# Second layer of a fused two-layer kernel: turns three units later, second LoRA factor's gating around the last downs, kernel split in units 48 to 51, rank projection ahead of the convolution

### Which function is being tuned?

```python
# layer 0: x = x + down(silu(gate(mix(x))) * up(mix(x))), mix: a per-sample 32x32 matrix
# layer 1, with x of 64 x 32 x 512:
out = conv1d(x, weight, 9 taps, padding 4, 4 groups)        # along the 512
z = out + (c @ c_weight.T)[:, :, None] + bias[None, :, None]
base_out = z @ kernel + bias
A_eff = einsum('bn,nri->bri', gate, lora_A)                 # 16 factors, 8 groups, rank 32
B_eff = einsum('bn,nor->bor', gate, lora_B)
delta = B_eff @ (A_eff @ z)  +  lora_B_shared @ (lora_A_shared @ z)
x = x + base_out + delta
```

### Which lines change?

The turns, splits, convolutions, contexts and turns back of the second layer start three steps later (TURN_AT 48 to 51); the rank projection and linear start two steps later (AX_AT 57 to 59, LIN_AT 58 to 60). The first factor's gating goes from steps 45 to 48 to steps 48 to 51. The second factor's gating goes from steps 50 and 51 to step 56: its first half stands ahead of that step's downs, its second half behind them. The kernel's four splits go from steps 52, 54, 55 and 56 to 48, 49, 50 and 51 on ScalarE, each a step later on GpSimd, so their loads and buffers are placed anew. Within a step the rank projection now stands ahead of the convolution. The low half of the shared second factor is made in four parts instead of one, and ScalarE adds the context behind its other work of a step rather than ahead of it.

```diff
--- before.py
+++ after.py
@@ -36,15 +36,16 @@
 POOLED = 2
 
 
-LORA_A_AT, LORA_B_AT = UNITS - 11, UNITS - 6
-TURN_AT = UNITS - 8
+LORA_A_AT, LORA_B_AT = UNITS - 8, UNITS
+KERNEL_AT = UNITS - 8
+TURN_AT = UNITS - 5
 SPLIT_AT = TURN_AT + 1
 CONV_AT = TURN_AT + 2
 CTX_AT = TURN_AT + 3
 BACK_AT = TURN_AT + 4
-KERNEL_AT = (UNITS - 4, UNITS - 2, UNITS - 1, UNITS)
-AX_AT = UNITS + 1
-LIN_AT = UNITS + 2
+SHARED_AT = UNITS + 2
+AX_AT = UNITS + 3
+LIN_AT = UNITS + 4
 STEPS = LIN_AT + TB * H // P + 1
 
 
@@ -70,14 +71,14 @@
     out = []
     if 0 <= v - LORA_A_AT < PH:
         out.append((("lora_a", v - LORA_A_AT), "dve2"))
-    if 0 <= v - LORA_B_AT < 2:
-        out.append((("lora_b", v - LORA_B_AT), "dve2"))
+    if v == LORA_B_AT:
+        out.append((("lora_b", 1), "dve2"))
     if 0 <= v - LIN_AT < TB * C:
         out.append((("lin", *divmod(v - LIN_AT, C)), "dve2"))
+    if v >= AX_AT and (v - AX_AT) % C == 0 and (v - AX_AT) // C < TB:
+        out.append((("ax", (v - AX_AT) // C), "dve2"))
     if 0 <= v - CONV_AT < NQ:
         out.append((("conv", v - CONV_AT), "act2"))
-    if v >= AX_AT and (v - AX_AT) % C == 0 and (v - AX_AT) // C < TB:
-        out.append((("ax", (v - AX_AT) // C), "dve2"))
     return out
 
 
@@ -110,6 +111,8 @@
     codes(3 * AHEAD)
     for u in range(STEPS):
         tb, it = divmod(u, IT)
+        if u == LORA_B_AT:
+            add("dve2", "lora_b", 0)
         for g in range(G):
             prep = u + AHEAD < IT
             if u < UNITS:
@@ -208,7 +211,7 @@
         terms = load[:, 4096:5120].rearrange("p (n o k) -> p n o k", n=4, k=KX)
 
         def k_f(k):
-            return load[:, 0:512] if k == 0 else load[:, 1536 + 512 * k:2048 + 512 * k]
+            return load[:, (0, 512, 1536, 4608)[k]:(0, 512, 1536, 4608)[k] + 512]
         la_f = load[:, 2048:4096].rearrange("p (k n) -> p k n", k=4)
         lb_f = la_f
         shb_f = load[64:96, 1024:1536]
@@ -216,9 +219,9 @@
 
 
         ar = wgu[:, 0:3072].rearrange("p (h k t r) -> p h k t r", h=2, k=PH, t=TB)
-        cin = wgu[:, 3072:5152].rearrange("p (s h b m) -> p s h b m", s=2, h=2, b=QB)
-        kr = wgu[:, 5152:9248].rearrange("p (h k c m) -> p h k c m", h=2, k=PH, c=C)
-        br = wd[0:96, 0:4096].rearrange("p (t h c m) -> p h t c m", h=2, t=TB, c=C)
+        cin = wgu[:, 7168:9248].rearrange("p (s h b m) -> p s h b m", s=2, h=2, b=QB)
+        kr = wgu[:, 3072:7168].rearrange("p (h k c m) -> p h k c m", h=2, k=PH, c=C)
+        br = wd[0:96, 2048:6144].rearrange("p (t h c m) -> p h t c m", h=2, t=TB, c=C)
         turned = load[:, 4096:4608]
         couts = (load[:, 512:1024], load[:, 4608:5120])
         backs = (load[:, 1536:2048], load[:, 3584:4096])
@@ -358,14 +361,13 @@
             sp.wait_ge(filled, place[("mix", TB - 1, G - 1)] + 1)
             sp.dma_start(la_f, lora_a).then_inc(la_in, 16)
             sp.dma_start(k_f(0), k_raw[:, 0:512]).then_inc(k_in, 16)
+            for k in range(1, PH):
+                sp.dma_start(k_f(k), k_raw[:, 512 * k:512 * (k + 1)]).then_inc(k_rest_in[k - 1], 16)
             sp.dma_start(shb_f, shared[64:96, 0:H]).then_inc(shared_in, 16)
             sp.wait_ge(agg_ready, TB)
             sp.dma_start(sha_f.rearrange("p k r -> p (k r)"), shared[:, H:]).then_inc(shared_in, 16)
             is_filled(sp, "lora_a", PH - 1)
             sp.dma_start(lb_f, lora_b).then_inc(lb_in, 16)
-            is_filled(sp, "lora_b", 1)
-            for k in range(1, PH):
-                sp.dma_start(k_f(k), k_raw[:, 512 * k:512 * (k + 1)]).then_inc(k_rest_in[k - 1], 16)
             for n in range(TB * C):
                 tb, c = divmod(n, C)
                 is_freed(sp, "lin", tb, c)
@@ -498,8 +500,7 @@
                 if c == 0:
                     is_freed(pe, "ax", tb)
                     is_freed(pe, "lora_b", tb // 2)
-                    if tb == 0:
-                        pe.wait_ge(sh_b_lo, 1)
+                    pe.wait_ge(sh_b_lo, tb + 1)
                 for n, (w, x) in enumerate(THREE):
                     last = pe.matmul(t, br[:, w, tb, c, :], axr(tb)[:, x, :], start=False, stop=(n == 2))
                 last.then_inc(filled, 1)
@@ -680,31 +681,31 @@
             def kernel_hi(k):
                 act.wait_ge(k_rest_in[k - 1] if k else k_in, 16)
                 if k == 0:
-                    is_filled(act, "up", UNITS - 5, G - 1)
+                    is_filled(act, "up", UNITS - 8, G - 1)
                 act.activation(kr[:, 0, k].rearrange("p c m -> p (c m)"), k_f(k), ACT.Copy).then_inc(k_hi, 1)
 
             def second_layer_first(v):
 
                 if at_step(v, LORA_A_AT + 1, PH):
                     lora_a_hi(v - LORA_A_AT - 1)
-                if at_step(v, LORA_B_AT + 1, 2):
-                    lora_b_hi(v - LORA_B_AT - 1)
                 if ax_step(v - 1) is not None:
                     lora_down_hi(ax_step(v - 1))
+
+            def second_layer_last(v):
+
+                if v == LORA_B_AT + 1:
+                    lora_b_hi(1)
+                if at_step(v, SPLIT_AT, NQ):
+                    turned_hi(v - SPLIT_AT)
                 if at_step(v, CTX_AT, NQ):
                     add_ctx(v - CTX_AT)
-
-            def second_layer_last(v):
-
-                if at_step(v, SPLIT_AT, NQ):
-                    turned_hi(v - SPLIT_AT)
-                if v in KERNEL_AT:
-                    kernel_hi(KERNEL_AT.index(v))
+                if at_step(v, KERNEL_AT, PH):
+                    kernel_hi(v - KERNEL_AT)
                 if v == LORA_A_AT + 1:
                     act.wait_ge(shared_in, 32)
                     act.activation(ar[:, 0, :, :, 64:96], sha_f.unsqueeze(2).to_broadcast([P, PH, TB, R]),
                                    ACT.Copy).then_inc(sh_hi, 1)
-                if v == LORA_B_AT + 4:
+                if v == SHARED_AT:
                     act.activation(br[64:96, 0, :, :, :].rearrange("p t c m -> p t (c m)"),
                                    shb_f.unsqueeze(1).to_broadcast([R, TB, H]), ACT.Copy).then_inc(sh_hi, 1)
                 if at_step(v, BACK_AT, NQ):
@@ -742,6 +743,8 @@
                     first_group(u, 0)
                 if 1 <= u <= UNITS:
                     silu(u - 1)
+                if u == LORA_B_AT + 1:
+                    lora_b_hi(0)
                 if u < UNITS:
                     first_group(u, 1)
                 if LAG <= u < UNITS + LAG:
@@ -857,11 +860,11 @@
                     add_down(u - LAG, 1)
                 if u == LORA_A_AT + 2:
                     shared_a_lo()
-                if u - 1 in KERNEL_AT:
-                    kernel_lo(KERNEL_AT.index(u - 1))
+                if at_step(u, KERNEL_AT + 1, PH):
+                    kernel_lo(u - KERNEL_AT - 1)
                 if u in (UNITS, UNITS + 1):
                     pool.wait_ge(added, (u - LAG + 1) * POOLED)
-                    pool.wait_ge(k_lo, PH - 1 if u == UNITS else PH)
+                    pool.wait_ge(k_lo, PH)
                     lora_pads(u - UNITS)
 
 
@@ -963,11 +966,10 @@
                                              br[0:64, 0, tb, :, :].rearrange("p c m -> p (c m)"), ALU.subtract)
                 last.then_inc(freed["dve2"], 1)
 
-            def shared_b_lo():
+            def shared_b_lo(tb):
                 dve.wait_ge(sh_hi, 2)
-                dve.tensor_tensor(br[64:96, 1, :, :, :].rearrange("p t c m -> p t (c m)"),
-                                  shb_f.unsqueeze(1).to_broadcast([R, TB, H]),
-                                  br[64:96, 0, :, :, :].rearrange("p t c m -> p t (c m)"),
+                dve.tensor_tensor(br[64:96, 1, tb, :, :].rearrange("p c m -> p (c m)"), shb_f,
+                                  br[64:96, 0, tb, :, :].rearrange("p c m -> p (c m)"),
                                   ALU.subtract).then_inc(sh_b_lo, 1)
 
             def lora_down_lo(tb):
@@ -995,19 +997,21 @@
 
                 if at_step(v, LORA_A_AT + 1, PH):
                     lora_a_lo(v - LORA_A_AT - 1)
-                if at_step(v, LORA_B_AT + 1, 2):
-                    lora_b_lo(v - LORA_B_AT - 1)
+                if v == LORA_B_AT + 1:
+                    lora_b_lo(0)
                 if ax_step(v - 1) is not None:
                     lora_down_lo(ax_step(v - 1))
 
             def second_layer_last(v):
 
+                if v == LORA_B_AT + 1:
+                    lora_b_lo(1)
                 if at_step(v, TURN_AT, NQ):
                     turn(v - TURN_AT)
                 if at_step(v, CTX_AT, NQ):
                     turn_back(v - CTX_AT)
-                if v == UNITS:
-                    shared_b_lo()
+                if at_step(v, SHARED_AT, TB):
+                    shared_b_lo(v - SHARED_AT)
                 if at_step(v, LIN_AT, TB * C):
                     finish(*divmod(v - LIN_AT, C))
                 if at_step(v, BACK_AT, NQ):
@@ -1075,7 +1079,7 @@
                     add_down(u - LAG, 3)
                 if u == LORA_A_AT - 2:
                     select_gates()
```

(2 more changed lines are left out.)

### What did one profiled run look like?

How to read it: one execution, slowest core, us unless ns; L and a number is a source line. 1 busy time by engine, 2 the same in 40 slices (tenths; PEclk the granted TensorE clock), 3 DMA queues, 4 the chain that set the end, 5 groups by cost and what they waited for, 6 DMA issues and landing times. The chain is left out here.

```text
span 490.7 us, 6750 instructions
## 1 busy us (share of the span) xinstructions
PE 463.7 (95%) x2037; PEld 370.7 (76%) x2037; DVE 391.3 (80%) x594; ACT 285.3 (58%) x533; POOL 340.6 (69%) x276
## 2 busy tenths in 40 slices
PE   4799999999999999999999999999999789999997
PEld 3668888878887888887788887876677567777775
DVE  3499999989999899999988999895699776262431
ACT  4567687657666766666766656655568744243210
POOL 1877897669999878999977998885478893110000
PEclk9999999999999999999999999999999979999999
DMA  8464553340000002000002000020100001011112
GB/s 324 154 214 131 166 174 102 162 171 2 1 1 1 1 1 87 0 2 0 0 3 87 33 0 1 1 86 1 65 2 0 1 1 43 22 44 43 65 43 86
DMA packets 11172, 28.45 MB, mean 58 GB/s; under 512 B 1248, under 2 KB 1504, under 8 KB 9856
## 3 DMA queue, kind: packets, MB, share of 16 engines
q1 hardware_dynamic: 10992, 27.76, 16.1%
q10 hardware_dynamic: 144, 0.26, 0.2%
HBM read 23.82 MB, written 4.19 MB: 57 GB/s over the span
## 5 line engine op out<-in xcount | busy, mean ns | idle before, releaser
L899 DVE SCALAR_TENSOR_TENSOR acc<-psum,kc,acc 128x512 f32<-128x512 f32 x336 | 235.6, 744 | 17.8 <-PE psum L422 16.0
L422 PE MATMUL psum<-mixed,wgu 128*128 128x512 f32 x896 | 246.6, 393 | 2.5 <-DVE wd L961 2.5
L422 PEld LDWEIGHTS psum<-mixed,wgu 128*128 128x128 f32 x896 | 166.1, 188 | 39.8 <-DVE wd L961 3.3
L434 PE MATMUL psum<-hid,wd 128*128 128x512 f32 x448 | 140.1, 397 | 9.8 <-POOL hid L799 9.1
L811 POOL TENSOR_TENSOR resid<-resid,part 128x512 f32<-128x512 f32 x112 | 145.0, 1294 | 2.1 <-ACT part L599 2.0
L587 ACT ACTIVATE acc<-psum,kc 128x512 f32<-128x512 f32 x112 | 77.0, 687 | 67.4 <-PE psum L422 57.1
L793 POOL TENSOR_TENSOR acc<-acc 128x512 f32<-128x512 f32 x56 | 73.9, 1320 | 53.5 <-ACT acc L577 52.2
L434 PEld LDWEIGHTS psum<-hid,wd 128*128 128x128 f32 x448 | 84.2, 190 | 31.7 <-issue 7.3
L910 DVE SCALAR_TENSOR_TENSOR resid<-psum,kc,resid 128x512 f32<-128x512 f32 x112 | 83.0, 743 | 0.0
L599 ACT ACTIVATE part<-psum,kc 128x512 f32<-128x512 f32 x112 | 76.6, 684 | 2.3 <-PE psum L434 2.3
L799 POOL TENSOR_TENSOR hid<-acc,hid 128x512 fp32r<-128x512 f32 x56 | 72.6, 1296 | 0.7 <-ACT hid L592 0.7
(11 more groups left out here) (102 smaller groups left out, 323.8 us busy)
## 6 DMA issues: line engine op xcount, KB each, us to landing
load<-codes SPq DMA_DIRECT2D x22, 256.0 KB, 3.3
resid<-codes SPq DMA_DIRECT2D x20, 256.0 KB, 3.2
load<-x_rows SPq DMA_DIRECT2D x4, 1024.0 KB, 6.0
resid<-x_phase SPq DMA_DIRECT2D x4, 1024.0 KB, 4.8
out<-part SPq DMA_DIRECT2D x16, 256.0 KB, 2.0
load<-lora_a SPq DMA_DIRECT2D x1, 1024.0 KB, 4.8
load<-k_raw SPq DMA_DIRECT2D x4, 256.0 KB, 3.6
load<-lora_b SPq DMA_DIRECT2D x1, 1024.0 KB, 4.8
```

Of the source, the lines that this page charges most:

```text
L422: last = pe.matmul(t, wgu_v[:, it, kind, g, :], mixed_v[:, tb % 2, half, g, :], start=(half == 0), stop=(half == 1))
L434: last = pe.matmul(t, wd_v[:, it, c, :], hid[:, u % HBUF, half, :], start=(half == 0), stop=(half == 1))
L899: dve.scalar_tensor_tensor(a, bank(name, u, g), sgu[:, u % IT, kind, g:g + 1], a, ALU.mult, ALU.add).then_inc(freed["dve"], 1)
```

### What were the times without the change?

| | |
|---|---|
| time, median of 3 runs | 492.47 us (492.19 to 492.5) |
| profiled execution, its own time | 492.53 us |
| span of the profiled execution | 490.7 us |
| mean granted TensorE clock | 0.993 |
| busy: TensorE, VectorE, GpSimd, ScalarE | 463.7, 391.3, 340.6, 285.3 us |

### What was expected?

It took TensorE's fixed order as the bound, so that only interruptions count: at most 9.4 us gained against 5 us for GpSimd's splits and 4.5 us at the first rank projection, about nothing, so 492.7 us, between 489.0 and 496.5 us.

### What happened to the run time?

New time over old: 1.0169, so slower.

The kernel as changed takes 500.7 us (median of 4 runs, 500.33 to 501.17) against 492.39 us before; the ratio is 1.0169 (95% interval 1.0156 to 1.0181). It is 8.3 us slower. The profiled execution has a span of 498.7 us and a mean granted clock of 0.979, where it was 490.7 us and 0.993.

What follows compares the result with a forecast made beforehand.

Steps and rivals of the forecast that it cites:

- the sum: Whole kernel: gains of at most 9.4 us against added costs of 5 and 4.5 us, or about nothing.
- from two places: What the change adds: GpSimd's kernel splits in units 49 to 52, about 5 us, and the first rank projection, 4 to 5 us.
- The way to a slower kernel that the prediction thought strongest: First rank projection's wait grows, lowers the clock again, gives back 2.2 us, ends at 495 us; 0.43 for slower overall.
- pure gain, filling a hole: Second factor's two gatings go around the last downs, where TensorE waits; most of 6.0 us and 2.2 us can go.
- What goes, 6.0 us of waits and 2.2 us of clock: Last units: most of TensorE's 6.0 us waiting for GpSimd's low half and 2.2 us of lowered clock (392-400 us) can go.
- The projection ahead of the convolution, 1.2 us: Ahead of linear's last matmuls: splits behind the rank projection are covered three times of four, gaining 3 x 0.4 = 1.2 us.
- The kernel's splits on GpSimd, 5 us: Units 49 to 52: a unit takes GpSimd 7.2 us against VectorE's 6.0 us, so four units lose about 5 us.
- The first rank projection, 4 to 5 us of waiting: Its last input comes from convolution 3 through ScalarE and VectorE; two convolutions cover it, leaving 4 to 5 us of waiting.

### Why was the prediction wrong?

It forecast 492.7 us, no change; the kernel took 500.7 us, outside the range of 489.0 to 496.5 us.

**The main cause, which had no term in the sum.** The diff also moves the context additions from the head of ScalarE's step to its end. They empty the bank of the convolution of the step before, and TensorE wants that bank again eight tiles later, in the middle of the next unit. At the head of the step the bank was free in time; at the end it is not. Two units waited 2.8 and 2.7 us for it, and the granted clock averaged 0.79 from 354 to 378 us, which by estimate cost about 5.1 us more on 59 matmuls. With the additions alone put back at the head of the step the changed kernel took 490.4 us instead of 500.7 us, below the 492.5 us of the kernel before. With the additions alone moved to the end in the kernel before, it took 504.4 us, with five such waits of 10.6 us together. So this one move is the main cause of the 8.3 us: it costs 10.3 us in the changed kernel and 12 us in the kernel before. The prediction listed what the change adds as coming "from two places", GpSimd's splits and the first rank projection; that list is the step that failed, as it put the context's new place at nothing without a reason. It counted work per engine and unit, and this move adds no work on any engine, it only delays a release. The way to a slower kernel that the prediction thought strongest, a longer wait at the first rank projection and 495 us, is not what happened: that wait was 3.1 us, shorter than forecast.

**A second cause, also left out.** The prediction put the second factor's gating around the last downs as pure gain, filling a hole. But the buffer of the second turn back lies in the space of that factor's load, and waits for the gating. As the gating came later, VectorE stood still for 9.2 us, with the low half that frees the gating's bank behind it in its order; TensorE then waited 4.0 us for that bank, in the middle of the last downs, where the gating at its old place had cost it 2.5 us. With the buffer moved elsewhere, and nothing else, the changed kernel took 495.4 us (494.2 to 497.7 us), 5.3 us less. The two causes overlap: both put right gave 490.4 us, no better than the first alone, since ScalarE then held up the same bank by waiting 4.1 us for a convolution. With the buffer moved, and the additions at the head of the step up to step 56 and at its end from step 57 on, in which ScalarE copies the gated factor, it took 488.0 us.

**What goes, 6.0 us of waits and 2.2 us of clock: half right.** The waits of the last downs for GpSimd's low half did go, as forecast. The clock did not come back: with the new waits two stretches of 24 us had a mean granted clock of 0.79, where the kernel before had one of 0.86.

**The projection ahead of the convolution, 1.2 us: right.** The waits ahead of the last matmuls of linear fell from 1.6 to 0.3 us, though no run changed this order alone.

**The kernel's splits on GpSimd, 5 us: too much.** The prediction put each split at 2.03 us, so that a unit would take GpSimd 7.2 us, against 6.0 us on VectorE. That was the mean of four splits of 1.75, 1.75, 3.33 and 1.29 us. The longest and the shortest, on GpSimd in the kernel before:

```profile
395.77 3.33 POOL L821 TENSOR_TENSOR wgu<-load,wgu 128x512 fp32r<-128x512 f32 x1
...
404.04 1.29 POOL L821 TENSOR_TENSOR wgu<-load,wgu 128x512 fp32r<-128x512 f32 x1
```

and what VectorE did beside them:

```profile
394.83 3.12 DVE L968 TENSOR_TENSOR wd<-load,wd 32x2048 fp32r<-32x2048 f32 x1
397.99 1.66 DVE L947 TENSOR_TENSOR mixed<-load,mixed 128x512 fp32r<-128x512 f32 x1
...
404.19 1.69 DVE L947 TENSOR_TENSOR mixed<-load,mixed 128x512 fp32r<-128x512 f32 x1
```

All three of VectorE's take two inputs from SBUF, and the times fit two engines that take turns. The split of 3.33 us began while VectorE's L968 ran, and ended 1.15 us after that; the two of 1.75 us began while an L947 ran, and ended 1.15 and 1.16 us after it. The split of 1.29 us began 0.15 us ahead of VectorE's L947; here VectorE was the one held up, with 1.69 us for an operation that took 0.65 us at 362 us, and it ended 0.55 us after the split. In the units to which the splits moved VectorE mostly adds from PSUM, and the four took 1.30 us each. By the Trainium skill (GPSIMD Engine Reference, section 1, Specifications) GpSimd shares its SBUF interfaces with VectorE and contends with VectorE instructions that have two SBUF inputs. The trace agrees, with the 3.33 us and the 1.69 us, though no run here took the overlap apart. So with four operations of 1.29 us a unit came to 6.5 us on GpSimd, not 7.2 us, against VectorE's 6.0 us, which by the prediction's reckoning makes 2 us in four units. (Two of the four units had one operation more on GpSimd, of 1.30 and 1.19 us, which that reckoning left out.) With the splits cut to a sixteenth of their columns the kernel took 497.8 us, about 3 us less, clock included; the 5 us were too much, and the splits were not the main cause.

**The first rank projection, 4 to 5 us of waiting: the path was right, the size somewhat high.** It waited 3.1 us in the changed kernel, 3.9 us with the context back at the head of the step, and 5.0 us in the kernel of 488.0 us. The last input did come by the path that was forecast: in the changed kernel ScalarE's copy of the shared factor ran from 402.5 to 404.5 us, then the high and the low half of piece 3, up to 405.9 us, and TensorE went on at 406.0 us. The two convolutions that cover the wait took 5.6 us there, at a lowered clock, where 18 matmuls take 4.0 us at the upper level; so the low clock hid about 1.6 us of it, by estimate. Why the wait is longer where the waits ahead of it are gone is argued and not shown: TensorE comes there sooner, and the path behind convolution 3 does not get shorter by as much.

The sum's own terms were thus off by about 2 to 3 us at most each; the 8 us came from waits for which it had no term.

### What carries over to other kernels?

When work moves within an engine's order, ask of each operation not only what it costs but what it releases, and count in the consumer's order how soon that is wanted: a bank in a ring of eight is wanted eight tiles later, and two waits there, 5.5 us together, cost this kernel 10.3 us, the lowered clock behind them included. When a producer moves later, look for everything that shares its buffer and waits for it; one such wait in an engine's order holds up all that stands behind it. Look at the spread of a group, and at what ran beside its slow members, before its mean is carried to another place as a price.

### What was not expected of the hardware?

The runs of one of the kernels differed by far more than those of the kernel before (492.0 to 492.7 us), and their granted clock differed with them. The kernel before with the context moved to the end took 502.16, 503.55, 505.25 and 509.4 us at mean granted clocks of 0.993, 0.99, 0.986 and 0.975: the lower the mean clock, that is the more of the run at the lower of the two levels (1.2 and 2.4 GHz), the longer the run. Its profile was taken of the fastest of these. It has three waits of 2.7 us one unit apart, which end at 370.0, 382.2 and 392.8 us, and the clock fell behind only the first of them, and then once more, from 414 us on:

```profile
366.00:372.00 6.00, 3.27 (x13) 2.35 (x12) 3.29 (x5) 4.22 (x10) 5.39 (x5) 0.93 0.00 1
372.00:378.00 6.00, 6.00 (x22) 4.73 (x22) 4.12 (x7) 1.23 (x3) 1.89 (x2) 0.79 0.02 3
...
414.00:420.00 6.00, 4.94 (x16) 3.62 (x15) 4.14 (x8) 0.23 (x1) 1.82 (x3) 0.72 0.12 44
```

In the changed kernel it fell behind both of its waits of that length, to 0.51 from 360 to 366 us and to 0.72 from 372 to 378 us. So a short wait had no fixed price in these runs.
